# Edge MLP of a graph network: a wait on TensorE's progress ahead of every sixth GpSimd transfer

## What was changed

`fetch_rows` and `put` take a function `pace`, called ahead of each transfer. In the loop over the chunks it makes GpSimd wait, ahead of the transfers 1, 7, 13, 19 and 25 of each stretch of 28, until TensorE has transposed a certain unit; a semaphore that nothing waits for (`tick`) is then incremented. `EACH` is 3 * 28 / 14 = 6: the 84 transfers of a chunk are dealt out over its 14 units. The fetch of "z" asks for units 0 to 4 of chunk c (m0 to m4), the write for units 4 to 8 (m4 to z1), the fetch of "m" for units 9 to 13 (z2 to z6). The very first fetch and the writes behind the loop have no such waits.

```diff
-def fetch_rows(pool, ring, table, rows, numbers, kind, c):
+def fetch_rows(pool, ring, table, rows, numbers, kind, c, pace=None):
 
     b, e = c % AHEAD, KINDS[kind]
     for k in range(CHUNK):
+        if pace is not None:
+            pace(k)
         pool.indirect_dma_start(
...
+    EACH = 3 * CHUNK // (2 * Q)
...
+            def follow(c, first):
+
+                def pace(k):
+                    if k % EACH == 0:
+                        pool.wait_ge(turned, min(2 * Q * c + (first + k) // EACH + 1, len(units)))
+                        pool.sem_inc(tick, 1)
+
+                return pace
+
-            def put(n, pieces):
+            def put(n, pieces, pace=None):
...
-                for k in [G * p + g for p in pieces for g in range(G)]:
+                for m, k in enumerate([G * p + g for p in pieces for g in range(G)]):
+                    if pace is not None:
+                        pace(m)
                     pool.indirect_dma_start(
...
-            def fetch(kind, c):
+            def fetch(kind, c, pace=None):
...
-                fetch_rows(pool, ring, table, rows, tiles[KINDS[kind]], kind, c)
+                fetch_rows(pool, ring, table, rows, tiles[KINDS[kind]], kind, c, pace)
 
             fetch("m", AHEAD)
             for c in range(NC):
                 if c + AHEAD < NC:
-                    fetch("z", c + AHEAD)
+                    fetch("z", c + AHEAD, follow(c, 0))
                 if c >= 1:
-                    put(c - 1, ALL)
+                    put(c - 1, ALL, follow(c, CHUNK))
                 if c + 1 + AHEAD < NC:
-                    fetch("m", c + 1 + AHEAD)
+                    fetch("m", c + 1 + AHEAD, follow(c, 2 * CHUNK))
```

## What the kernel has to compute

```python
h = relu(x @ pre_w1 + pre_b1) @ pre_w2 + pre_b2
msg = relu(h[src] @ conv_w + conv_b)
agg = segment_sum(msg, dst, num_segments=h.shape[0])
h = concatenate([h, agg], axis=-1)
out = tanh(relu(h @ post_w1 + post_b1) @ post_w2 + post_b2)
```

## Where the time went without the edit

| | us |
|---|---|
| median of 3 runs (lowest, highest) | 10529.95 (10526.13, 10545.73) |
| the profiled execution's own time | 10541.83 |
| its span on the core | 10540.1 |
| GpSimd busy | 5959.5 |
| TensorE busy | 3731.3 |
| VectorE busy | 3339.3 |
| ScalarE busy | 1626.4 |

### Its profile

The page is one execution under the profiler, slowest core; times in us unless marked ns, Lnnn a source line. Parts: engine busy times, 40 slices in busy tenths (PEclk is TensorE's granted clock), DMA queues, the critical chain, the costliest instruction groups (busy, mean ns, idle before and its releaser), DMA issues. The chain is left out here.

```text
span 10540.1 us, 51987 instructions
## 1 busy us (share of the span) xinstructions
PE 3731.3 (35%) x13686; PEld 1864.2 (18%) x13749; DVE 3339.3 (32%) x7179; ACT 1626.4 (15%) x3019; POOL 5959.5 (57%) x5982
## 2 busy tenths in 40 slices
PE   3433314311977775575992343320220000000000
PEld 1001113200433232232441232320110000000000
DVE  6665535412632232232444464320230000000000
ACT  4655400000432221111221000000110000000000
POOL 3556646774034425555222664677557676767775
PEclk8665557655988887787996676665665555555555
DMA  5000010001100000000002111110221111111101
GB/s 162 3 12 12 13 24 6 6 7 26 49 17 13 13 14 9 12 12 12 10 13 55 10 17 18 12 15 18 79 63 12 13 11 11 13 11 6 6 6 53
DMA packets 288668, 229.96 MB, mean 22 GB/s; under 512 B 174761, under 2 KB 260173, under 8 KB 283983
## 3 DMA queue, kind: packets, MB, share of 16 engines
q0 software_dynamic: 191360, 62.66, 6.8%
q1 hardware_dynamic: 95462, 156.50, 5.1%
q10 hardware_dynamic: 1548, 7.40, 0.2%
HBM read 112.75 MB, written 113.33 MB: 21 GB/s over the span
## 5 line engine op out<-in xcount | busy, mean ns | idle before, releaser
L2544 POOL DMA_INDIRECT prop_rows<-step,places x1176 | 1205.7, 1025 | 369.5 <-issue 362.2
L1691 PE MATMUL nmlp_mid_ps<-nmlp_hid,w_self 128*128 128x500 f32 x1600 | 769.4, 626 | 87.9 <-DVE nmlp_mid L1802 76.7
L1209 PE MATMUL steps_bank<-ident,msgs 128*16 128x128 f32 x4 | 1.5, 382 | 2201.9 <-remote 1104.1
L1948 POOL DMA_INDIRECT t_mlp<-emlp_res_rows,tile_write x392 | 406.4, 1037 | 657.1 <-DVE emlp_res_rows L2136 539.4
L742 POOL DMA_INDIRECT sorted_once<-low_a_data,low_a_place x392 | 383.1, 977 | 361.1 <-DVE low_a_place L655 246.0
L997 POOL DMA_INDIRECT layer_rows<-t_h,b_gather x392 | 376.0, 959 | 336.9 <-POOLq L86 144.2
L1605 POOL DMA_INDIRECT edge_rows<-t_h,tile_src x392 | 378.6, 966 | 285.3 <-DVE emlp_stack L1459 168.3
L1802 DVE TENSOR_SCALAR nmlp_mid<-nmlp_mid_ps,w_self_b 128x500 f32<-128x500 f32 x400 | 293.7, 738 | 735.2 <-PE nmlp_mid_ps L1691 408.6
L742 POOL DMA_INDIRECT sorted_src<-high_a_data,high_a_place x392 | 392.3, 1001 | 236.4 <-issue 114.1
L2565 DVE TENSOR_TENSOR msgs<-prop_rows,weight 128x128 f32<-128x128 f32 x196 | 57.9, 295 | 1472.8 <-DMA prop_rows<-step,places 948.4
L1273 POOL DMA_INDIRECT t_y<-msgs,a_write_i x392 | 426.7, 1088 | 120.0 <-issue 120.0
(11 more groups left out here) (420 smaller groups left out, 9350.2 us busy)
## 6 DMA issues: line engine op xcount, KB each, us to landing
prop_rows<-step,places POOLq DMA_INDIRECT x1176
t_agg<-zero SPq DMA_DIRECT2D x12, 1400.0 KB
nrel_sums<-t_agg SPq DMA_DIRECT2D x25, 672.0 KB
emlp_same<-same_flat SPq DMA_DIRECT2D x14, 896.0 KB
step<-msgs SPq DMA_DIRECT2D x18, 448.0 KB
t_mlp<-nmlp_res_rows POOLq DMA_DIRECT2D x25, 265.6 KB
sorted_once<-low_a_data,low_a_place POOLq DMA_INDIRECT x392
sorted_src<-high_a_data,high_a_place POOLq DMA_INDIRECT x392
```

The costliest lines, as they stand in the source:

```text
L1691: last = nc.tensor.matmul(mid_ps[:, h, 0:M], w["self"][:, j, h * P:(h + 1) * P], hid[:, u % 2, j, :], start=(j == 0), stop=(j == 1))
L1948: pool.indirect_dma_start(out=out, out_offset=bass.IndirectOffsetOnAxis(ap=tiles[2][:, c * CHUNK + k:c * CHUNK + k + 1], axis=0), in_=res_ ...
L2544: pool.indirect_dma_start(out=rows[:, g, k * width:(k + 1) * width], out_offset=None, in_=table, in_offset=bass.IndirectOffsetOnAxis(ap=ga ...
```

## Measured

The kernel now needs 0.81% less time.

| | median | runs | own time of the profiled execution | its span |
|---|---|---|---|---|
| before | 10528.04 us | 10508.19 to 10545.73, 4 | 10541.83 us | 10540.1 us |
| after | 10431.55 us | 10416.33 to 10447.95, 4 | 10447.95 us | 10446.2 us |

The change makes the kernel faster: ratio 0.9919, 95% interval [0.9894, 0.9943]. Its median lies 97 us under that of before; the ratio is an estimate of its own over the runs and not the quotient of the two medians, which is 0.9908. The forecast was 29 us. The median lies 8 us under the low end of the range (10440); the ratio times the forecast's 10529.95 us gives 10445 us, just inside it. One correction of what stands ahead of the prediction: edge_mlp_phase begins at L1889 of before, not at L1887.

The account below looks back on a forecast made before the run. It took GpSimd's long unbroken transfer runs, starving other engines' waits in the edge stage, as the bound. 10541.8 - 32 (shorter runs) + 3 (late transfers) = 10513 us, off the median 10501 us; range 10440 to 10540.

Parts of the forecast that it names:

- What bounds the kernel: Edge stage: long unbroken runs of GpSimd transfers starve the other engines' waits, some 70 us per fetching chunk.
- Open gates: Gates in z fetch, write and m fetch: TensorE already past the unit, so no wait; only seven, before 25th transfers, close.
- earlier gates close: Rival, z fetch: GpSimd reads TensorE's progress late, 19th-transfer gate closes too, run of 46, 88 us gained, 10442 us; chance 0.12.
- The price of a shorter run: Tanh wait in fetching chunks: 0.92 of the 5.04 us removed ahead of release, 4.6 us each, 32 us over seven.
- Open gates are free: All stretches: satisfied waits and the increments cost nothing, as the ordinary 0.30 us gap shows.
- open gates might themselves let the others through: Fetching chunks: if they fall towards 106 us, open gates are not free but release the other engines.
- The late transfers beside the write: Last four z-fetch transfers, issued beside m2 to m4 before the write: 0.4 us per chunk, 3 us in all.
- slower: Rival, write: late transfers use up the room before it and its 28 starve; +45 to +130 us, likelier 10575 us; chance 0.11.
- that spacing transfers gains nothing: From the skill's one-cycle completion write: completions cannot starve anybody, so the sum would be 10530 us.

Follow-up runs that it names:

- e9_memsets: Against the kernel before: no gates; GpSimd writes a small tile eight times ahead of the 19th transfer of the z fetch in chunks 1 to 7; ratio 0.9909.
- e3_old_unit: Against the changed kernel: all gates kept, but those at the 19th and 25th transfer of the z fetch ask for m2; ratio to before 1.0037.
- the first comparison: The original measurement of the changed kernel against the kernel before: ratio 0.9919, tanh waits 334.2 us before and 239.9 us after.
- group 2: Second chip's set: before and the change run again, beside single gates at the 13th and at the 1st transfer; the change gave ratio 0.9858.
- group 1: First follow-up chip's set: four kernels with different gate tables, run beside before (median 10408.52 us); ratios 0.9893, 0.9995, 1.0037 and 1.0038.
- e1_only19: Against the changed kernel: only the gate ahead of the 19th transfer of each z fetch is left, asking for m3; ratio to before 0.9893.
- the two kernels with open gates alone: e3_old_unit and e4_others: variants of the changed kernel's gate table in which no gate closes; ratios to before 1.0037 and 1.0038.
- e2_without19: Against the changed kernel: all gates but the one ahead of the 19th transfer of the z fetch; ratio to before 0.9995.
- the single gate: Only the 19th-transfer gate of the z fetch, rerun beside the changed kernel on one chip; ratio to before 0.9897, the change 0.9905.
- e5_gate13: Against the changed kernel: one gate per chunk, ahead of the 13th transfer of the z fetch, asking for m3; ratio to before 1.0024.
- e6_gate1: Against the changed kernel: one gate per chunk, ahead of the first transfer of the z fetch, asking for m3; ratio to before 1.0013.
- e4_others: Against the changed kernel: no gates in the z fetch, those of the write and the m fetch kept; ratio to before 1.0038.

## Review

### Why the prediction was right in sign and wrong in size

**What bounds the kernel: right.** The fetching chunks lose their time in waits that the run of transfers holds up, and ending the run sooner, at the right place, gives it back. Chunks that only write didn't change. e9_memsets, which changes nothing but the run, shows it best.

**"Open gates": this step failed.** The prediction compared the moment at which GpSimd reaches a gate with the moment at which TensorE had finished the unit, found 35 us of slack at the 19th transfer and called the gate open. But inside the run a finished unit and a unit that a waiting engine knows of are two things. The text itself had the row that says so, VectorE taking m1's product 37 us after it was made. It kept that for a rival at 0.12, because one wait inside the run, at the second fetch, had passed at once. That row bears only on old news, as the prediction noted; e3_old_unit shows that older news does pass. The rival "earlier gates close" is what happened: pause at the 19th transfer, run of 46, and 7 x 12.6 = 88 us, where the tanh's waits fell by 94.3 us and the edge stage by some 80 us. That the two executions differ by 93.9 us as well is partly luck, since 16.3 us of it lie ahead of the stage. By its own rows that rival deserved more than 0.12.

**The price of a shorter run: about right as a rate, in the place where it applied.** The forecast counted a share of 0.92 of the transfers taken out ahead of the release. With ten out, 12.6 us, the waits fell by 13.5 us each in the first comparison, by 15.8 us in group 2 (332.8 to 221.9) and by some 10.5 us in group 1 (e1_only19 beside the two kernels with open gates alone). With four out (e2_without19), 5.04 us, they fell by some 3 us. That kernel's time against before, from -22 to +11 us, excludes the forecast's -29 us for the gate with its open companions. For the gate by itself it doesn't: beside the kernels whose gates are all open e2_without19 is 43 and 45 us faster.

**"Open gates are free": not settled.** For it: the gaps of 0.30 us in every kernel, and the 8 us between the change and the single gate, with intervals of 30 us. Against it: 1.0037 and 1.0038 for two kernels with open gates alone. The prediction's other idea, that open gates might themselves let the others through, is out as a gain: in those two the tanh waits as long as in before.

**The late transfers beside the write.** They were priced at 3 us in all. In the kernel after they are ten, not four, and after them the write waits 3.5 us; the six periods behind the last fetch are 5 us longer in one execution (102.6 us against 97.2 right behind it), but 5 us shorter in group 2, so no price shows. The rival "slower" was right that this room can run out: at the 13th transfer it has.

**What the skill's pages said.** The page "DMA: Bandwidth & Descriptors" of the Trainium skill says that on trn2 the write which signals a completion costs about one cycle; it stands under "Anatomy of one DMA — SWDGE (gpsimd) path" and not in the section that the prediction names. What that write costs no run shows. The prediction's conclusion from it, that spacing transfers gains nothing, is its own and is wrong: e9_memsets puts 8.1 us between the starts of two transfers (4475.90 and 4484.00), once per chunk, and gains 0.9%.

### What to carry to other kernels

A long unbroken run of GpSimd's indirect transfers can hold up the waits of the other engines (here ScalarE's and VectorE's), and GpSimd's own on another engine too. So inside such a run don't judge a wait by when its producer finished, but by when engines beside it got the same kind of news. The cure was a break of 7 to 8 us in the transfers, filled with a wait or with other work; shorter ones were not tried. It should be placed so that the transfers behind it don't join the next stretch into a run as long as the one it cut: look at the gap before the next stretch, and stop moving the break earlier when that gap is down to the ordinary one. One well placed gate did here what fifteen did.

### What the runs showed of the hardware

- The delay grows within a run. In the kernel after (run from 4500.46) VectorE takes at 4507.75 what TensorE finished at 4505.83 + 1.88 = 4507.71, 7 us into the run. What was finished 17.1 and 22.6 us into it is taken 20.3 and 25.4 us late. The first pair:

```profile
4505.83 1.88 PE L2021 MATMUL emlp_mid_ps<-emlp_msgs,w_agg 128*128 128x512 f32 x4
...
4507.75 0.75 DVE L2140 TENSOR_SCALAR emlp_mid<-emlp_mid_ps,w_self_b 128x512 f32<-128x512 f32 x1 [2.61 <-issue]
```

- The tanh is mostly let go 5 to 9 us after the start of the last transfer ahead of a break: 6.5 to 8.4 us in before's seven chunks, 7.8 to 7.9 in after's, 7.5 to 8.0 in e9_memsets, 7.0 to 7.3 in e5_gate13, 5.5 to 7.8 in e2_without19 and 5.5 to 5.7 in e6_gate1. It isn't bound to that: in e4_others three of seven come at -0.8, 2.5 and 3.3 us.
- TensorE's increment reached GpSimd within 35.5 us when it was made 15 us into the run (m2, after), and was not read 33 us after it was made 25 us into it (m3, after). Both fit a delay that grows; what carries the increments, or delays them, no run here tells.
- News from one engine to another is late there. GpSimd's waits on its own memsets, within the break, took 0.15 us each (e9_memsets); no wait of an engine on itself was tried while transfers go out.
